# Down projection fed block by block, the third norm inside its last quarter, and gate/up begun on half of the tokens

### What is the reference?

```
z0 = layernorm(x)
h  = rmsnorm(z0)                    ; qkv = bitlinear(h, Wqkv); rope; causal attention in 8 blocks
x1 = z0 + bitlinear(ctx, Wo)
gate, val = split(rmsnorm(x1) @ Wup.T)
sv = silu(gate) * val               # 4096 columns
x2 = x1 + bitlinear(sv, Wdn)
xo = x + x2                         # residual around the block
z  = layernorm(xo)                  # the "third norm"
g, u = split(z @ ternary(Wgu).T)    # 16384 columns
out = xo + rms(silu(g) * u) @ ternary(Wpr).T

bitlinear(x, w): x is scaled by 127 / max|x| of its token and rounded,
                 w is scaled by 1 / mean|w| (whole matrix), rounded and clipped to -1, 0, 1
ternary(w):      the same with one scale for every 64 neighbouring weights
```

### What does the change do?

The fences 2, 3 and 4 are gone and each wait is on the data itself. `sv` is still scaled by VectorE, but 12 of its 32 slices are rounded by ScalarE, and the first block of the down projection begins as soon as four slices and one weight unit are ready, over all eight token tiles. The down weights are rounded by ScalarE in two passes (`dn_round`) and clipped by VectorE in one (`dn_clip`). The eight units of the mean of |Wdn| that lay in the output projection move into the QKV stage, where VectorE sums them; the other 24 begin four steps later in the up projection. `x2_add` is spread over steps 2 to 9 of the up projection. `x2` is read back from HBM into whole tiles. The sums of the third norm are taken over 1536 columns before the last block, and the first four token tiles are normed and turned while TensorE works on the last four; gate/up then runs units 0 to 2 on the first half of the tokens before it has the second.

```diff
 sync:
-        for n in range(12): load_wo(n)
-        for n in range(4): load_dn_mean(n)
-        for n in range(12, 16): load_wo(n)
-        for n in range(4, 8): load_dn_mean(n)
+        for n in range(16): load_wo(n)
...
-        fence_wait(e, 2)
         for n in range(32):
-            if n >= 2: e.wait_ge(S("dn_quant"), n - 1)
+            e.wait_ge(S("up_mm"), 124 + 4 * n) if n < 2 else e.wait_ge(S("dn_a"), n - 1)
             e.dma_start(out=wfsd[n % 2], in_=wdn_u[n])
...
 gpsimd:
+        for tc in range(NTC - 1, -1, -1):      # after slices 0..31-2*tc are rounded
+            e.dma_start(out=xo1_t(tc), in_=x2_hbm[tc * 128:(tc + 1) * 128, :])
+        for tc in range(NTC):
+            e.wait_ge(S("xo_add"), 24 + tc + 1)
+            e.dma_start(out=xo1_hbm[tc * 128:(tc + 1) * 128, :], in_=xo1_t(tc))
 tensor:
-        fence_wait(e, 2)
+        for c in range(8):                     # block w = 0
+            e.wait_ge(S("svq_a"), na); e.wait_ge(S("svq_v"), nv)
+            e.wait_ge(S("dn_quant"), c + 1)
+            for tc in range(NTC):
+                mm = dn_block(0, c, tc)
+        for w in range(1, 4):
             for g in range(2):
                 for c in range(8):
                     e.wait_ge(S("dn_quant"), 8 * w + c + 1)
                     for ti in range(4):
                         tc = g * 4 + ti
-                        if c == 0 and w:
+                        if c == 0:
                             e.wait_ge(S("xo_add"), 8 * (w - 1) + tc + 1)
+                        mm = dn_block(w, c, tc)
+                    if w == 3 and g == 1:      # c: 2 turn(0), 3 sum(0), 4 turn(1),
+                        ...                    # 5 turn(2), 6 sum(1), 7 turn(3)
-        fence_wait(e, 3)
-        for tc in range(NTC): (turn zb16, one tile at a time)
-        fence_wait(e, 4)
+        gu_matmuls(0, 0); z_turn(4); group_sum(2); gu_matmuls(1, 0); z_turn(5)
+        gu_matmuls(2, 0); z_turn(6); z_turn(7); group_sum(3)
+        for u in range(3): gu_matmuls(u, 1)
+        for u in range(3, NGU): (as before)
 scalar:
+        def dn_round(n):
+            w, c = n // 8, n % 8
+            A(e.activation(out=wfsd[n % 2], in_=wfsd[n % 2], func=AF.Identity, scale=sw["dn"], bias=cMAG))
+            A.wait()
+            e.wait_ge(...)                     # dn_free of chunk c, from block w - 1
+            e.activation(out=wqd[c], in_=wfsd[n % 2], func=AF.Identity, bias=cNMAG).then_inc(S("dn_a"), 1)
+        for c in range(8):
+            dn_round(c)
+            for kk in range(4):
+                if by_scalar(4 * c + kk):      # p % 4 == 3 or p % 8 == 5
+                    svq_round(4 * c + kk)      # two passes over 128x1024
+        for n in range(8, 32):
+            dn_round(n)
+        (part_sq over 1536 columns of each tile, last_sums over the last 512, norm_scale;
+         weight(0), weight(1), weight(2) of gate/up between them)
 vector:
-            if n < 4:
-                x2_add(2 * n)
-                x2_add(2 * n + 1)
+            if 2 <= j < 10 and th:
+                x2_add(j - 2)
...
+        for p in range(32):
+            nxt = sv_scaled(p + 1) if p < 31 else 0
+            svq_out(p, step)
+            step = nxt
+            if p % 4 == 3:
+                dn_clip(p // 4)
+        for c in range(7):
+            dn_clip(8 + c)
+        dn_add(0, range(8))
+        dn_clip(15)
+        for w in range(1, 3):
+            dn_add(w, range(4))
+            for c in range(7):
+                dn_clip(8 * (w + 1) + c)
+            dn_add(w, range(4, 8))
+            dn_clip(8 * (w + 1) + 7)
+        (sums over 1536 columns; dn_add(3, 0..3); norm_stats, norm_out, z_keep of tiles 0 to 3
+         with finish(0) and finish(1) between; dn_add(3, 4..7); tiles 4 to 7 with finish(2))
```

More of the change, by code:

```diff
@@ L192, in build_program @@
     inv_ssv, mtok, ctok = scol(8), scol(8), scol(8)
-    wfsd = [PV(162, 128, 2048, F32), PV(170, 128, 2048, F32)]
+    wfsd = [PV(162 + 8 * i, 128, 2048, F32) for i in range(2)]
     wqd = [PV(4 * i, 128, 2048, BF16) for i in range(8)]
-    qa_d, qb_d = PV(178, 128, 2048, BF16), PV(182, 128, 2048, BF16)
-    x2rd = [PV(186 + 2 * i, 128, 512, F32) for i in range(4)]
-    a_dn = scol(8)
-    zb16, sqs5, zscr = PV(160, 128, D, BF16), PV(164, 128, D, BF16), PV(168, 128, D, F32)
-    l3c = [[scol() for _ in range(6)] for _ in range(NTC)]
@@ L204, in h2_t @@
-    def h2_t(m):
[L205 to L214, removed]
@@ L215, in build_program, with xo1_t, by_scalar, svq_done @@
-    outsc = [PV(8 + 4 * i, 128, T, F32) for i in range(2)]
-    rr3b = PV(16, 128, T, F32)
+    def xo1_t(tc):
+        return PV(32 + tc * 8, 128, D, F32)
+    def by_scalar(p):
+        return p % 4 == 3 or p % 8 == 5
+    def svq_done(p):
+        a = len([q for q in range(p + 1) if by_scalar(q)])
+        return a, p + 1 - a
+    a_dn = scol(8)
+    def covered(p):
+        return 31 - (66 + 2 * (31 - p)) // 4
+    zb16 = [PV(4 * i, 128, D, BF16) for i in range(2)]
+    sqs5 = V(3840, 128, D, BF16)
@@ new lines, in build_program, with zbank, gpos, gs_bank @@
+    l3c = [[scol() for _ in range(8)] for _ in range(NTC)]
+    zT = [PV(32 - 16 * i, 128, 16 * 512, BF16).rearrange("p (k t c) -> p k t c", k=16, t=4) for i in range(2)]
+    def zbank(t):
+        return 0 if t < 4 else 6
+    def gpos(o):
+        return (0, 3, 1, 4, 2, 5)[o] if o < 6 else o
+    def gs_bank(n):
+        return pm[2 + n] if n < 2 else pm[5]
+    def h2_t(m):
+        return PV(48 + m * 2 if m < 56 else 2 * (m - 56), 128, T, BF16)
+    stg = [PV(162 + 8 * i, 128, 2048, F32) for i in range(2)]
@@ L217, in build_program @@
+    wab = [PV(178 + 4 * i, 128, 2048, BF16) for i in range(2)]
+    wqg = [PV(186 + 4 * i, 128, 2048, BF16) for i in range(3)]
+    scl = [V(7936 + 256 * i, 128, 128, BF16) for i in range(2)]
+    half = V(8448, 128, 128, BF16)
+    ssacc = V(3840, 128, T, F32)
+    silu_g = [PV(160 + i, 128, 512, BF16) for i in range(2)]
+    xo1rd = [PV(16 + 4 * i, 128, T, F32) for i in range(2)]
+    outsc = [PV(24 + 4 * i, 128, T, F32) for i in range(2)]
+    rr3b = PV(32, 128, T, F32)
     NTU, NJ = NGU + NPR, 16
@@ L276, in sync @@
[L276 to L285, removed]
@@ L286, in sync @@
-        e.wait_ge(S("x2_st"), 16 * NTC)
+        for n in range(16):
+            load_wo(n)
+        e.wait_ge(S("x2_stA"), 64)
         for n in range(24):
             if n >= 4:
-                e.wait_ge(S("mean_abs"), 72 + n - 3)
+                e.wait_ge(S("mean_abs"), 64 + n - 3)
             e.dma_start(out=dring[n % 4], in_=wdn_u[8 + n]).then_inc(S("dm_ld%d" % (n % 4)), 16)
-        e.drain().then_inc(S("end_sp"), 1)
-        fence_wait(e, 2)
         for n in range(32):
-            if n >= 2:
-                e.wait_ge(S("dn_quant"), n - 1)
+            if n < 2:
+                e.wait_ge(S("up_mm"), 124 + 4 * n)
+            else:
+                e.wait_ge(S("dn_a"), n - 1)
@@ L297, in sync @@
             e.dma_start(out=wfsd[n % 2], in_=wdn_u[n]).then_inc(S("dw_ld%d" % (n % 2)), 16)
-        e.drain().then_inc(S("end_sp"), 1)
-        fence_wait(e, 3)
[L301 to L305, removed]
-        fence_wait(e, 4)
         for n in range(NTU):
-            if n >= 2:
+            if n < 2:
+                e.wait_ge(S("dn_a"), 31 + n)
+            else:
@@ L324, in gpsimd, with load_x @@
         e.wait_ge(S("mean_abs"), 48)
[L325 to L328, removed]
+        for r in range(24):
+            w, p = r // 3, r % 3
+            if r >= 4:
+                v, q = (r - 4) // 3, (r - 4) % 3
+                if q < 2:
+                    e.wait_ge(S("mean_abs"), 48 + 2 * v + q + 1)
+                else:
+                    e.wait_ge(S("dn_part"), v + 1)
+            e.dma_start(out=mring[r % 4], in_=wo_u[2 * w + p] if p < 2 else wdn_u[w]).then_inc(
+                S("om_ld%d" % (r % 4)), 16)
         e.wait_ge(S("at_s"), 16)
         for tc in range(NTC):
-            e.dma_start(out=y1_t(tc), in_=x_in[tc * 128:(tc + 1) * 128, :]).then_inc(S("y1x_ld%d" % tc), 16)
+            e.dma_start(out=y1_t(tc), in_=x_in[tc * 128:(tc + 1) * 128, :]).then_inc(S("tile_ld%d" % tc), 16)
         e.wait_ge(S("at_pv"), 32)
         e.dma_start(out=fnw_s, in_=fnw_in).then_inc(S("fnw_ld"), 16)
+        e.wait_ge(S("o_mm"), 16)
+        def load_x(k):
+            t = (k + 4) % 8
+            e.dma_start(out=xrd2[k % 2], in_=x_in[t * 128:(t + 1) * 128, :]).then_inc(S("xr_ld%d" % (k % 2)), 16)
+        for k in range(2):
+            load_x(k)
         e.wait_ge(S("o_mm"), 24)
@@ L338, in gpsimd @@
             e.dma_start(out=upw[n % 4], in_=wup_u[n]).then_inc(S("up_ld%d" % (n % 4)), 16)
-        fence_wait(e, 2)
[L340 to L346, removed]
+            if 9 <= n < 25 and n % 2:
+                k = (n - 9) // 2
+                t = (k + 4) % 8
+                e.wait_ge(S("x2_done"), k + 1)
+                e.dma_start(out=x2_hbm[t * 128:(t + 1) * 128, :], in_=y1_t(t)).then_inc(
```

(254 more changed lines are left out.)

142 lines of the change are left out of this document (59 added, 83 removed).

### What does the profiler show before the change?

One profiled execution on the slowest core, in us unless ns is written; L12 is line 12 of the kernel. 1 busy time (PEld: TensorE's weight loads), 2 busy tenths in 40 slices (PEclk: granted clock), 3 DMA queues, 4 the chain that ended last, 5 costly groups with the idle time before them and its releaser, 6 DMA issues.

```text
span 3259.9 us, 43275 instructions; the slowest of 8 cores (3246.0 to 3259.9 us)
## 1 busy us (share of the span) xinstructions
PE 2788.0 (86%) x15814; PEld 1409.7 (43%) x15814; DVE 1816.4 (56%) x2446; ACT 1563.8 (48%) x1541; POOL 95.5 (3%) x166
## 2 busy tenths in 40 slices
PE   0059999678789999359937999999999999999999
PEld 0024444443334444124424555555555555555554
DVE  4756631782421111676555666666666666556565
ACT  4768884465423331000025666666665665444443
POOL 0000000000000000000100000000000000000000
PEclk9999999679899999679968999999999999999999
DMA  9965541155497754045423333333434334544442
GB/s 306 333 216 215 211 153 38 40 194 188 124 253 197 168 116 78 0 168 194 155 103 139 133 136 137 131 141 130 142 130 141 131 137 137 171 164 168 156 172 100
DMA packets 79585, 500.85 MB, mean 154 GB/s; under 512 B 10256, under 2 KB 11536, under 8 KB 25872
## 3 DMA queue, kind: packets, MB, share of 16 engines
q1 hardware_dynamic: 58096, 403.69, 35.2%
q0 software_dynamic: 21280, 94.38, 11.9%
HBM read 506.43 MB, written 25.17 MB: 163 GB/s over the span
## 4 chain that ended last, share of the span: by engine, by line
PE 78%; DMA 10%; DVE 7%; issue 2%; ACT 2%; SPq 1%; DVEq 0%; ACTq 0%; POOLq 0%
PE pm L605 27%; PE pm L638 14%; PE pm L519 12%; PE pm L400 10%; PE pm L564 6%; PE pm L587 5%; DMA arena<-wq_u 4%; DVE arena L908 2%; DMA arena<-wdn_u 2%; DVE arena L911 2%; DMA arena<-x 2%; DMA arena<-wo_u 1%; DVE arena L905 1%; PE pm L369 1%; DVE arena L904 1%
## 5 line engine op out<-in xcount | busy, mean ns | idle before, releaser
L908 DVE TENSOR_TENSOR arena<-arena 128x2048 bf16<-128x2048 bf16 (+5 forms) x858 | 917.4, 1075 | 152.9 <-DMA arena<-x 51.1
L605 PE MATMUL pm<-arena 128*128 128x512 bf16 x4096 | 906.6, 379 | 0.0
L834 ACT ACTIVATE arena<-arena 128x2048 bf16<-128x2048 f32 x192 | 366.7, 1910 | 581.9 <-DVE arena L908 566.4
L605 PEld LDWEIGHTS pm<-arena 128*128 128x128 bf16 x4096 | 395.9, 98 | 454.3 <-issue 2.2
L519 PE MATMUL pm<-arena 128*128 128x512 bf16 x2048 | 446.9, 381 | 18.5 <-DVE arena L908 16.1
L638 PE MATMUL pm<-arena 128*128 128x512 bf16 x2048 | 452.5, 379 | 0.2 <-issue 0.2
L908 DVE TENSOR_TENSOR arena<-arena,pm 128x512 f32<-128x512 f32 (+1 forms) x350 | 221.4, 681 | 313.6 <-PE pm L519 298.0
L837 ACT ACTIVATE arena<-arena 128x2048 bf16<-128x2048 f32 x192 | 366.5, 1909 | 56.2 <-PE pm L605 30.6
L400 PE MATMUL pm<-arena 128*128 128x512 bf16 x1536 | 344.5, 381 | 10.1 <-DVE arena L905 10.1
L519 PEld LDWEIGHTS pm<-arena 128*128 128x128 bf16 x2048 | 200.8, 98 | 263.3 <-issue 25.5
L905 DVE TENSOR_SCALAR arena<-pm 128x128 bf16<-128x128 f32 (+1 forms) x195 | 56.4, 289 | 435.5 <-PE pm L587 429.8
(11 more groups left out here) (105 smaller groups left out, 1565.4 us busy)
## 6 DMA issues: line engine op xcount, KB each, us to landing
arena<-wgu_u SPq DMA_DIRECT2D x128, 1024.0 KB, 4.9
arena<-wq_u SPq DMA_DIRECT2D x88, 1024.0 KB, 10.4
arena<-wdn_u SPq DMA_DIRECT2D x64, 1024.0 KB, 6.2
arena<-wpr_u SPq DMA_DIRECT2D x64, 1024.0 KB, 5.5
arena<-wup_u POOLq DMA_DIRECT2D x64, 512.0 KB, 6.6
arena<-x POOLq DMA_DIRECT2D x16, 1024.0 KB, 13.5
arena<-wo_u POOLq DMA_DIRECT2D x16, 1024.0 KB, 6.6
arena<-wo_u SPq DMA_DIRECT2D x16, 1024.0 KB, 6.9
```

The lines of the kernel that those rows point to most:

```text
L605: mm = e.matmul(pm[o % 5][:], kc(wqg[u % 3])[:, k, :], actT[:, k, th * 4:th * 4 + 4, :].rearrange("p t c -> p (t c)"), start=k == 0, stop= ...
L834: e.activation(out=wab[n % 2], in_=stg[n % 2], func=AF.Abs).then_inc(S("tw_abs"), 1)
L908: return e.tensor_tensor(out=out, in0=a, in1=b, op=op)
```

### What were the times without the change?

| What | us |
|---|---|
| median of three executions | 3261.38 |
| the profiled execution, its time and the span of its slowest core | 3261.48, span 3259.9 |
| TensorE / VectorE / ScalarE busy | 2788.0 / 1816.4 / 1563.8 |
| TensorE busy in 1330 to 1400 | 5.69 |
| TensorE busy in 1430 to 1450 | 16.46 |
| TensorE busy in 1650 to 1740, where the granted clock is 0.50 from 1660 on | 19.42 |
| TensorE busy in 2000 to 2600 | 600.0 |
| granted TensorE clock, mean of the span | 0.950 |
| ScalarE, one pass over 128x2048 float32 (L834) | 1.91 |
| DMA of 1 MB of Wdn, issue to landing, median | 6.2 |

### Faster or slower?

The edit saved 4.5% of the run time.

The median of four executions falls from 3261.76 us (3260.61 to 3263.86) to 3116.14 us (3113.89 to 3117.87). The ratio is 0.9552, 95% interval 0.9536 to 0.9569: 145.6 us saved, 126 were forecast. Every ratio here is taken over undisturbed executions, since in some one die runs slower whatever the kernel.

The account below looks back on a forecast made before the run. TensorE was taken to bound the kernel before and after, idle in three stretches. Savings of 32 (down projection), 59 (third norm) and 35 us (output projection) sum to 126 us, giving 3136 us, range 3108 to 3175 us.

Parts of the forecast that it names:

- three weight units done ahead of the steady state: Gate/up after the third norm: three units done before the steady state, subtracted to leave 33 us of 92.
- Output and up projection: The second norm's wait (19.2 us) and the early additions of x (16.1 us) both go: 35 us, slightly more with the clock.
- the first term: Output projection: TensorE's 19.2 us wait for the second norm, behind the mean's units on ScalarE, goes.
- The other term: The 16.1 us that the early additions of x cost TensorE goes.
- Down projection: Block 0 runs behind the rounding, then a pause; the down projection ends near 1615 us, 32 us sooner.
- a pause of about 27 us: Before block 1 of the down projection: first additions stand behind the seventh clip, near 1440 us; TensorE pauses some 27 us.
- 4.6 us a weight unit: Block 1's down weights: ScalarE starts them after its slices, about 4.6 us a unit through two buffers.
- two terms: Down projection: block 0 ends near 1413 us; blocks 1 to 3 take 168 us, turns and clock recovery about 8 more.
- Third norm: After the down projection: the norm held TensorE 92 us; half now lies inside the last block, saving 59 us.
- 33 us remain of 92: Third norm: time left after the first half-unit and VectorE's work until steady gate/up, less three units done by then.
- about 30 us to the first half-unit: Third norm: about 30 us pass until gate/up's first half-unit.
- The way to end slower: Gate/up and last projection: ScalarE and VectorE order costs TensorE 0.8 us for each of 192 units, 154 us, 3289 us; given little.

### Why was the prediction right in direction and short by 20 us?

The kernel became 145.6 us faster because TensorE, which does the same matmuls as before, lost idle time in three places. Measured between the first and last matmuls of the stages, medians of eight cores: 46.9 us in the output and up projections, 32.4 us in front of and inside the down projection, 66.2 us around the third norm. The forecast of 126 us fell short in two of these: by 12 us in the first, where it left out a second wait that the same work caused, and by 7 us in the third, where it counted three weight units done ahead of the steady state and four were.

**Output and up projection: forecast 35 us, measured 46.9.** The forecast added the two waits that it had looked at: 19.2 us for the second norm and 16.1 us behind the early additions of `x`. The mechanism was right. The size of the first term was not: 32.6 us went in the output projection alone on the median core (148.2 to 115.6). The list of waits before had one more there, on VectorE's additions to the output projection:

```profile
PE pm L506 <- DVE arena L1124: 12.9, 1, 12.9
```

The mean's eight units stood ahead of four output weights in ScalarE's order too, VectorE clips those weights between its additions, and TensorE waits for the additions. On the slowest cores the stage shrank by 38.2 us (153.8 to 115.6), of which the two waits, 19.2 and 12.9, are 32.1; the other 6.1 go with the clock, whose mean was 0.88 over 700 to 860 us before and 1.00 over 700 to 820 after. With the eight units alone put back, the output projection took 151.9 us and the kernel 34 us more, by its ratio.

The other term was near: the up projection shrank by 14.3 us, less than 16.1, as its weight loads now make TensorE wait 8.9 us instead of 2.3 on the slowest core. Its cause is read from traces only. In the kernel before, VectorE stood still for tiles of `x` (10.31 and 11.51 us, in brackets), and TensorE then stood 11.07 us for VectorE; no run put the early additions back.

```profile
909.88 2.29 DVE L908 TENSOR_TENSOR arena<-arena 128x2048 f32<-128x2048 f32 x1 [10.31 <-DMA arena<-x]
923.68 2.29 DVE L908 TENSOR_TENSOR arena<-arena 128x2048 f32<-128x2048 f32 x1 [11.51 <-DMA arena<-x]
...
926.71 12.40 PE L519 MATMUL pm<-arena 128*128 128x512 bf16 x48 [11.07 <-DVE arena L908]
```

**Down projection: forecast 32 us, measured 32.4.** The forecast had block 0, the first 512 output columns, running behind the rounding, then a pause of about 27 us because VectorE's additions to block 0 stand behind the seventh clip of the weights of block 1, the next 512 columns. The pause is there, 33.8 us. With the additions put first and nothing else altered, the kernel took 20.5 us less and the pause was 14.4 us. So the gain is small beside the 54 us by which the first matmul could start earlier: with one wait that holds the down projection until all slices are rounded, the loss was only 14.5 us, since block 1's weights were then ready in time. The other 17.9 us of the gain stay in that kernel: the first down matmul came 14.8 us sooner than in the kernel before (92.9 to 78.1), and the rest 3.2 us sooner, although turns (transposes of the normed tiles) and sums lay inside it. The traces divide the 14.8: before, the first down matmul came 9.3 us after the last rounding (1409.28 to 1418.58), as the first weights were loaded only behind the fence; with the weights ready it came 0.35 us after. About 9 us are that, and about 6 the shorter rounding with 12 slices on ScalarE; neither was tried alone.

The forecast took 4.6 us a weight unit for the pause and left the DMA out. Two loads took 11.6 us while `x2` was read back; with the readback cut to 128 columns the pause was 27.9 us, and the stretch from the last up to the last down matmul 6.7 us shorter. That is most of the gap between 27 and 33.8. The sum came out at 32 all the same because two terms were a little long: block 0 ended 85 us after the last up matmul where 87 were forecast (1326 to 1413), and blocks 1 to 3 with turns took 173.6 us instead of 176.

**Third norm: forecast 59 us, measured 66.2.** The step that missed is the time left, "33 us remain of 92". 128 units of gate/up take 998.4 us at 7.80 each (one sum 0.89, 32 matmuls 6.91); on the slowest cores the stretch was 1088.4 us before and is 1021.9 now, so 23.5 of 90.0 us remain. (The 92 began at 1647.9 us, but the last down matmul starts at 1650.1.) The forecast had counted about 30 us to the first half-unit (one weight unit on half of the tokens), then VectorE until steady gate/up, less three units done by then. Its end was right and its parts were not. The 33 us and three units put the steady state about 56 us after the last down matmul, and it begins 55.7 us after (1569.04 to 1624.72). But the first half-unit starts 2.8 us after that matmul and not 30:

```profile
1571.80 3.61 PE L647 MATMUL pm<-arena 128*128 128x512 bf16 x16 [1.86 <-DVE arena L1391]
```

And by 1624.72 four units are done, not three: that one unit, 7.8 us, is the miss of this term. That the first mis-sized part did not reach the sum is luck, as the second part was too short by as much.

Two parts of the gain were isolated. With the norm put behind the last block, this stretch was 25.8 us longer, while the down projection, rid of the turns, was 5.2 us shorter: 20.6 us lost. With gate/up started on all tokens it was 10.5 us longer. If the two are independent, which was not tried, 29.9 of the 66.2 us are left for what neither run undid. For those only the trace of the kernel before speaks: one token tile every 8.8 us, each behind the one before, with TensorE at 1.2 GHz for the turns, and gate/up's first weights loaded only after the last fence, 18 us between the last turn and the steady state:

```profile
1657.03 1.30 DVE arena L904
1658.57 1.88 PE pm L369 x16
...
1664.34 1.21 DVE arena L904
1665.78 1.30 DVE arena L904
...
1720.05 1.88 PE pm L369 x16
1722.94 5.98 DMA arena<-wgu_u
1729.00 1.92 ACT arena L834
```

After the change the sums are taken early, the norm is one pass over each tile and not two, and three weight units are prepared meanwhile. How the 29.9 us divide among these stays open.

**The steady loop did not suffer.** The way to end slower was 0.8 us lost in each of 192 units of gate/up and last projection. The unit takes 7.80 us in both traces, and from the last gate/up matmul to the end it is 521.4 us before and 521.5 us after.

**The clock** followed the idle time. Its mean rose from 0.950 to 0.971 while nothing but idle stretches went. In the pause in front of block 1 it is 0.50, that is 1.2 GHz, over 1370 to 1400 us, and its mean over 1400 to 1410 us is 0.97 of 2.4 GHz, after matmuls had begun at 1395.4. The Trainium skill, "TensorE: Matmul & The Clock Gate", section "What's actually happening", says that the throttled state is the default and that activity releases it. The trace agrees: the clock is at 0.50 where TensorE is idle, and the slowest matmul of the down projection took 634 ns, the median one 379.

### What carries over to other kernels?

Read the whole list of waits of a stage before sizing a removal: work put early in one engine's order delays everything behind it, also through a second engine that waits in program order. When a stage is made to start sooner, look at once at what feeds the block after it; here 54 us of earlier start kept 14.5, and moving eight additions ahead of seven clips gave 20 us more. Where whole times scatter by a per cent, the first and last matmuls of each stage on all cores separate effects of 5 to 10 us that the ratios could not; even so, each stage here was read from one execution a kernel.

### What did the runs show of the hardware?

- In front of block 1 of the down projection a load of 1 MB took 4.9 to 5.0 us once the readback was over, 6.1 and 5.4 us with the readback cut to 128 columns, and 11.6 us while another queue read 1 MB tiles back (DMA share 1.00, 340 GB/s). The readback of one such tile took 14.95 us.
- VectorE clips a tile of 128x2048 bf16 values in 0.69 us, where its passes from float32 over the same size took 1.24 to 1.32 us and multiplying two bf16 tiles 1.23 us. So with the rounding on ScalarE a unit of down weights costs VectorE 0.69 us, where two passes from float32 and a multiplication cost 3.7 us before. The Trainium skill, "VectorE: DVE Perf Modes", section "The perf-mode tier table (the rule you actually need)", gives 693 ns for tensor_scalar on bf16 in SBUF and 1224 ns for tensor_tensor. The trace agrees.
- With eight cores multiplying, the granted clock was 1.00 on each of them over 1640 to 2500 us, in which TensorE was busy 854.5 to 860.0 of 860 us.
